# Gated cross-attention block on one core: the softmax row maximum moves from TensorE to VectorE

## The edit

The maximum is taken by VectorE alone. Per step: a reduction over the first 8 chunks and a transpose in 32x32 blocks, the same for the last 4, a reduction over both, four small copies to bring the four partition groups side by side, four small reductions to write the row maximum on every partition group, a copy that repeats it 32 times, and a block transpose that leaves it on all partitions (`max_use`, `spread_max`). The eight small matmuls of a step and ScalarE's copy of their result go. ScalarE copies the weighed values and the row sums out of PSUM (`take_w`), the normalisation reads that copy, and the next `k_use` waits for the copy. VectorE queues the second and third key remainder behind the third subtraction; ScalarE takes each third's high part right behind its exponential.

```diff
@@ -41,11 +41,14 @@
 KW = TK // KUSES
 CPK = NCH // KUSES
 R = REP * TQ
-RH = R // 2
+RB = R // 32
+EARLY = 4
+QUADS = 4
+CHAIN = 11
+LOWEST = -3.0e38
 BANKC = 2
 SB = NCH // BANKC
 SPARE = BANKC * R
-PIECE = 64
 VW = 2 * D
 HEADS4 = 4
...
@@ -145,16 +147,16 @@
         p_sb = sb("p_sb", [128, NT * F + 2 * TOK])
         pt = sb("pt", [128, 2 * NCH * R], F32R)
         ident = sb("ident", [128, 128])
-        ones = sb("ones", [128, 128])
-        ident_r = sb("ident_r", [128, 128], F32R)
         ones_r = sb("ones_r", [128, 128], F32R)
-        mx = sb("mx", [128, R], F32R)
-        negmax = sb("negmax", [128, 2], F32R)
-        shift = sb("shift", [128, R])
+        mx = sb("mx", [128, 2 * R])
+        turned = sb("turned", [128, 2 * R])
+        quad_mx = sb("quad_mx", [128, RB])
+        all_mx = sb("all_mx", [32, QUADS * RB])
+        row_mx = sb("row_mx", [128, RB])
         rs = sb("rs", [128, R])
         rs_hi = sb("rs_hi", [128, R], F32R)
         rs_lo = sb("rs_lo", [128, R], F32R)
-        rinv = sb("rinv", [128, R])
+        w_sb = sb("w_sb", [128, 2 * R])
         stats = sb("stats", [128, NT, 6])
         mv = sb("mv", [128, NT, 2])
         std = sb("std", [128, NT])
...
@@ -582,11 +580,11 @@
                 h = slice(p * REP, (p + 1) * REP)
                 nc.scalar.activation(qsh3[:, h, :], qo3[:, h, bass.ts(b, TQ)], copy).then_inc(qs_hi_ready, 1)
 
-            def take_shift(s):
-
-                act.wait_ge(shift_full, s + 1)
-                nc.scalar.activation(shift[0:CH, :].rearrange("p (h t) -> p h t", h=REP),
-                                     banks[0:CH, 0:REP, SPARE:SPARE + TQ], copy).then_inc(shift_ready, 1)
+            def take_w(s):
+
+                act.wait_ge(w_full, s + 1)
+                act.wait_ge(w_done, s + 1)
+                nc.scalar.activation(w_sb[:, :], banks[:, W_BANK, 0:2 * R], copy).then_inc(w_taken, 1)
 
             def exp_use(s, j):
 
@@ -617,18 +615,14 @@
                         split_q(b + 1, 0, g == 1)
                     else:
                         split_q(0, 0, True)
-                    take_shift(s)
-                    k_hi_use(s + 1, 0)
-                    exp_use(s, 0)
-                    k_hi_use(s + 1, 1)
-                    exp_use(s, 1)
-                    probs_hi(s, 0)
-                    k_hi_use(s + 1, 2)
-                    exp_use(s, 2)
-                    probs_hi(s, 1)
-                    probs_hi(s, 2)
+                    for j in range(KUSES):
+                        k_hi_use(s + 1, j)
+                        exp_use(s, j)
+                        probs_hi(s, j)
                     if p % 2 == 1:
                         sums_hi(s)
+                        if p == 1 or then != LAST:
+                            take_w(s)
                         continue
                     if p == 2 and then == LAST:
                         break
...
@@ -801,17 +795,33 @@
 
             def max_use(s):
 
-                dve.wait_ge(s_full, s + 1)
-                nc.vector.tensor_reduce(mx[0:CH, :], score.rearrange("p j c r -> p r j c"), AX.XY,
-                                        ALU.max).then_inc(max_ready, 1)
-
-            def neg_max(s):
-
-                dve.wait_ge(maxt_full, s + 1)
-                nc.vector.tensor_reduce(
-                    negmax[0:RH, :],
-                    banks[0:RH, 0:4, SPARE:SPARE + PIECE].rearrange("p (h i) n -> p h i n", h=2),
-                    AX.XY, ALU.max, negate=True).then_inc(negmax_ready, 1)
+                for h, (j0, j1) in enumerate(((0, EARLY), (EARLY, SB))):
+                    own = slice(h * R, (h + 1) * R)
+                    dve.wait_ge(s_full, 2 * s + (h + 1))
+                    nc.vector.tensor_reduce(mx[0:CH, own], score[:, j0:j1, :, :].rearrange("p j c r -> p r j c"), AX.XY,
+                                            ALU.max).then_inc(max_step, 1)
+                    dve.wait_ge(max_step, s * CHAIN + (2 * h + 1))
+                    nc.vector.transpose(turned[:, own], mx[:, own]).then_inc(max_step, 1)
+
+            def spread_max(s):
+
+                dve.wait_ge(max_step, s * CHAIN + 4)
+                nc.vector.tensor_reduce(quad_mx[:, :], turned[:, :].rearrange("p (h b n) -> p b h n", h=2, b=RB), AX.XY,
+                                        ALU.max).then_inc(max_step, 1)
+                dve.wait_ge(max_step, s * CHAIN + 5)
+                for q in range(QUADS):
+                    ins = nc.vector.tensor_copy(all_mx[0:32, q * RB:(q + 1) * RB], quad_mx[q * 32:(q + 1) * 32, :])
+                ins.then_inc(max_step, 1)
+                dve.wait_ge(max_step, s * CHAIN + 6)
+                for q in range(QUADS):
+                    nc.vector.tensor_reduce(row_mx[q * 32:(q + 1) * 32, :],
+                                            all_mx[0:32, :].rearrange("p (q b) -> p b q", q=QUADS), AX.X,
+                                            ALU.max).then_inc(max_step, 1)
+                dve.wait_ge(max_step, s * CHAIN + 10)
+                spread = turned[:, 0:R].rearrange("p (b n) -> p b n", b=RB)
+                nc.vector.tensor_copy(spread, row_mx[:, :].unsqueeze(2).to_broadcast([128, RB, 32])).then_inc(max_step, 1)
+                dve.wait_ge(max_step, s * CHAIN + 11)
+                nc.vector.transpose(shift, turned[:, 0:R]).then_inc(shift_ready, 1)
 
             def subtract(s, j):
 
@@ -819,7 +829,7 @@
                     dve.wait_ge(shift_ready, s + 1)
                 for_chunks = shift[0:CH, :].unsqueeze(1).unsqueeze(1).to_broadcast([CH, CPK // BANKC, BANKC, R])
                 nc.vector.tensor_tensor(third(j), score[:, j * BANKC:(j + 1) * BANKC, :, :], for_chunks,
-                                        ALU.add).then_inc(sub_done, 1)
+                                        ALU.subtract).then_inc(sub_done, 1)
 
             def row_sum(s):
 
@@ -827,14 +837,19 @@
                 nc.vector.tensor_reduce(rs[0:CH, :], p4[0:CH, :, :, :].rearrange("p j r c -> p r j c"), AX.XY,
                                         ALU.add).then_inc(rs_ready, 1)
 
-            def out_use(s, b, p, bank=W_BANK):
-
-                dve.wait_ge(w_full, s + 1)
-                nc.vector.reciprocal(rinv[:, :], banks[:, bank, R:2 * R]).then_inc(rinv_ready, 1)
+            def out_use(s, b, p, bank=None):
+
+                if bank is None:
+                    dve.wait_ge(w_taken, s + 2)
+                    src = w_sb[:, :]
+                else:
+                    dve.wait_ge(w_full, s + 1)
+                    src = banks[:, bank, 0:2 * R]
+                nc.vector.reciprocal(rinv, src[:, R:2 * R]).then_inc(rinv_ready, 1)
                 dve.wait_ge(rinv_ready, s + 1)
                 nc.vector.tensor_tensor(qo3[:, p * REP:(p + 1) * REP, bass.ts(b, TQ)],
-                                        banks[:, bank, 0:R].rearrange("p (h t) -> p h t", h=REP),
-                                        rinv[:, :].rearrange("p (h t) -> p h t", h=REP),
+                                        src[:, 0:R].rearrange("p (h t) -> p h t", h=REP),
+                                        rinv.rearrange("p (h t) -> p h t", h=REP),
                                         ALU.mult).then_inc(w_done, 1)
 
             def split_out(k):
@@ -856,7 +874,7 @@
                         for c in range(NCH):
                             v_lo_use(it * 2 + p // 2, c)
                     max_use(s + 1)
-                    neg_max(s + 1)
+                    spread_max(s + 1)
                     out_use(s, b, p)
                 if then != LAST:
                     return
...
@@ -986,7 +1006,7 @@
                                     xT[:, 0, f, :], xT[:, 1, f, :], f == 0, f == NF - 1)
                     ins.then_inc(use_full, 1)
 
-            def k_use(s, p, q, between=None):
+            def k_use(s, p, q):
 
                 if q == 2:
                     pe.wait_ge(k_done, s * KUSES + 1)
@@ -994,8 +1014,6 @@
                 dst = banks[:, K_BANKS[q], 0:KW].rearrange("p (q t) -> p q t", t=PW)
                 two = slice(q * KW // PW, (q + 1) * KW // PW)
                 for f in range(NF):
-                    if f == 2 and between is not None:
-                        between()
                     ins = three(dst, wkh[:, f, c], wkl[:, f, c], cxh[:, two, f, :], cxl[:, two, f, :],
                                 f == 0, f == NF - 1)
                 ins.then_inc(k_full, 1)
...
@@ -1048,30 +1062,10 @@
                     k = slice(c * CH, (c + 1) * CH)
                     ins = three(banks[0:CH, j, c % BANKC * R:(c % BANKC + 1) * R], k_hi[:, k], k_lo[:, k],
                                 qs_hi[:, r], qs_lo[:, r], True, True)
-                ins.then_inc(s_full, 1)
-
-            def turn_max(s):
-
-                pe.wait_ge(max_ready, s + 1)
-                for h in range(2):
-                    for i in range(2):
-                        at = i * (CH - PIECE)
-                        ins = nc.tensor.matmul(banks[0:RH, 2 * h + i, SPARE:SPARE + PIECE],
```

(66 more changed lines are left out.)

## The computation

```python
q = (query @ wq).reshape(b, tq, HQ, D)          # query = layernorm(x); HQ = 32, D = 128
k = (key @ wk).reshape(b, tk, HKV, D)           # key = value = ctx, tk = 1500, HKV = 8
v = (value @ wv).reshape(b, tk, HKV, D)
k = jnp.repeat(k, REP, axis=2)                  # REP = 4
v = jnp.repeat(v, REP, axis=2)
q = q * (1.0 / jnp.sqrt(jnp.asarray(D, q.dtype)))
scores = jnp.einsum('bqhd,bkhd->bhqk', q, k)
probs = jax.nn.softmax(scores, axis=-1)
out = jnp.einsum('bhqk,bkhd->bqhd', probs, v).reshape(b, tq, HQ * D)
x = x + jnp.tanh(g_xattn[0]) * (out @ wo)
x = x + jnp.tanh(g_ffn[0]) * ffn(layernorm(x))
```

## Baseline

| what | value |
|---|---|
| median of 3 runs | 1947.72 us (1945.66 to 1948.49) |
| profiled execution, its own time | 1952.05 us |
| its span | 1950.2 us, 32641 instructions |
| PE (TensorE matmul) | 1903.3 us busy, 98% |
| DVE (VectorE) | 1112.3 us, 57% |
| ACT (ScalarE) | 853.3 us, 44% |
| POOL (GpSimd) | 820.3 us, 42% |
| granted TensorE clock | 0.989 of full speed |

### Its profile

How to read it: one execution, slowest core, us unless ns; L and a number is a source line. 1 busy time by engine, 2 the same in 40 slices (tenths; PEclk the granted TensorE clock), 3 DMA queues, 4 the chain that set the end, 5 groups by cost and what they waited for, 6 DMA issues and landing times.

```text
span 1950.2 us, 32641 instructions
## 1 busy us (share of the span) xinstructions
PE 1903.3 (98%) x13204; PEld 1748.5 (90%) x13204; DVE 1112.3 (57%) x1205; ACT 853.3 (44%) x1373; POOL 820.3 (42%) x459
## 2 busy tenths in 40 slices
PE   7999999999999999999999999999999999998988
PEld 6889999999999999998999999999999999997755
DVE  2136666566565566565665665655665666664455
ACT  3434445353545344544444343544344544443332
POOL 3324435253635253635525263625263634434352
PEclk9999999999999999999999999999999999999988
DMA  4610101010101010103301010101010010103310
GB/s 151 223 43 21 44 0 63 0 63 0 63 0 63 0 63 0 43 11 122 146 1 64 0 63 0 63 0 63 0 63 0 22 41 21 44 1 122 117 32 19
DMA packets 21615, 90.45 MB, mean 46 GB/s; under 512 B 2938, under 2 KB 2938, under 8 KB 19012
## 3 DMA queue, kind: packets, MB, share of 16 engines
q1 hardware_dynamic: 21572, 89.83, 13.4%
HBM read 81.56 MB, written 8.26 MB: 46 GB/s over the span
## 4 chain that ended last, share of the span: by engine, by line
PE 58%; issue 21%; POOL 14%; ACT 3%; DVE 2%; DMA 2%; POOLq 0%; SPq 0%; ACTq 0%; DVEq 0%
PE banks L956 19%; PE banks L958 18%; PE banks L957 18%; POOL pt L463 10%; POOL cx_lo L432 2%; DMA stage<-wq 1%; ACT cx_hi L529 1%; POOL qs_lo L456 1%; PE banks L1069 1%; PE banks L1059 1%; ACT qs_hi L583 0%; DVE mx L805 0%; ACT p_sb L595 0%; ACT pt L600 0%; POOL wv_lo L432 0%
## 5 line engine op out<-in xcount | busy, mean ns | idle before, releaser
L463 POOL TENSOR_TENSOR pt<-p_sb,pt 125x896 fp32r<-125x896 f32 x192 | 414.4, 2173 | 769.2 <-ACT pt L600 769.2
L956 PE MATMUL banks<-wv_hi,cx_hi 128*125 128x256 f32 x1536 | 432.0, 281 | 4.7 <-DVE v_lo L799 4.7
L957 PE MATMUL banks<-wv_lo,cx_hi 128*125 128x256 f32 x1536 | 431.8, 281 | 0.0
L958 PE MATMUL banks<-wv_hi,cx_lo 128*125 128x256 f32 x1536 | 431.2, 281 | 0.0
L956 PE MATMUL banks<-cx_hi,wk_hi 128*128 128x500 f32 (+1 forms) x832 | 332.2, 399 | 0.0
L958 PE MATMUL banks<-cx_hi,wk_lo 128*128 128x500 f32 (+1 forms) x832 | 325.8, 392 | 0.0
L957 PE MATMUL banks<-cx_lo,wk_hi 128*128 128x500 f32 (+1 forms) x832 | 325.0, 391 | 0.0
L799 DVE TENSOR_TENSOR v_lo<-banks,v_hi 125x256 fp32r<-125x256 f32 x384 | 157.9, 423 | 280.3 <-ACT v_hi L575 280.2
L432 POOL TENSOR_TENSOR cx_lo<-stage,cx_hi 128x1000 fp32r<-128x1000 f32 (+2 forms) x105 | 266.2, 2580 | 75.0 <-ACT cx_hi L529 69.2
L956 PEld LDWEIGHTS banks<-wv_hi,cx_hi 128*125 128x125 f32 x1536 | 286.2, 186 | 6.7 <-DVE v_lo L799 5.5
L957 PEld LDWEIGHTS banks<-wv_lo,cx_hi 128*125 128x125 f32 x1536 | 285.8, 186 | 1.3
(11 more groups left out here) (135 smaller groups left out, 3471.3 us busy)
## 6 DMA issues: line engine op xcount, KB each, us to landing
stage<-ctx SPq DMA_DIRECT2D x96, 500.0 KB, 4.3
stage<-wq SPq DMA_DIRECT2D x8, 1024.0 KB
stage<-wo SPq DMA_DIRECT2D x8, 1024.0 KB
q_dram<-qo SPq DMA_DIRECT2D x4, 896.0 KB, 8.2
o_dram<-qo SPq DMA_DIRECT2D x4, 896.0 KB, 3.5
qo<-q_dram SPq DMA_DIRECT2D x4, 896.0 KB, 4.6
qo<-o_dram SPq DMA_DIRECT2D x4, 896.0 KB, 7.0
stage<-wk SPq DMA_DIRECT2D x2, 1024.0 KB
```

Of the source, the lines that this page charges most:

```text
L463: nc.gpsimd.tensor_tensor(third_of(pt_lo, j), third(j), third_of(pt_hi, j).bitcast(F32), ALU.subtract).then_inc(p_lo_done, 1)
L956: nc.tensor.matmul(dst, ah, bh, start=first, stop=False)
L957: nc.tensor.matmul(dst, ah, bl, start=False, stop=False)
L958: return nc.tensor.matmul(dst, al, bh, start=False, stop=last)
```

## On the chip

Change in run time: +2.1%.

The change makes the kernel slower: 1989.2 us (median of 4 runs, 1987.27 to 1993.04) against 1948.11 us (median of 4), a ratio of 1.0213 with a 95% interval of 1.0192 to 1.0234. The forecast was 1926 us. The profiled execution took 1987.27 us.

The account below looks back on a forecast made before the run. TensorE, 98% busy, was taken to bound the kernel; 65 us gained (53 plus 12) less about 43 us given back in waits made 1926 us, range 1890 to 1955.

Parts of the forecast that it names:

- The gain: On TensorE over all steps: 53 us from eight small matmuls fewer per step plus another 12 us in odd steps, 65 us.
- 53 us from the small matmuls: In each of 64 steps, removing the eight that turn and spread the maximum saves TensorE 0.83 us, 53 us in all.
- 12 us from the wait in the odd weighing: Last third of odd steps' weighing: about 0.4 us waiting for GpSimd's remainder should go, 12 us over some 31 steps.
- The place of the loss: Before the third key product in each odd step's successor, TensorE waits about 1.2 us for the first key remainder, 32 times.
- the length of the chain behind the two maxima: On VectorE, nine small dependent operations behind the two reductions and two transposes, estimated at 2.4 us.
- the forecast's 43 us given back: TensorE's waits for key remainder and values behind odd steps, 32 times: 48 us at most, 20 at least, about 43 netted.
- The first half of the chain: On VectorE, one reduction of 2.95 us becomes two reductions and two transposes, about 3.8 us.
- The strongest other side: Small VectorE operations cost full latency, chain 1 us longer, all 32 waits 2.5 us, time 1963 us; slower overall given 0.18.
- The values' wait: In each odd step's successor, a little after the key wait, TensorE waits some 0.3 us for the values, 32 times.
- Even steps hide the chain: In even steps VectorE's longer chain is hidden behind the scores and the weighing; no loss was counted there.

## Looking back

### Why the prediction was wrong

The main cause: taking the row maximum on VectorE puts a dependent chain of about 7.3 us between the row sum and the shift (1017.54 to 1024.82 us in one step), and the normalisation, the first subtraction and the first key remainder wait behind it. The keys of a step are made in three products, and the third writes the bank of the first, so it cannot start before VectorE has taken the first one's remainder. In every second step TensorE therefore stands idle ahead of its third key product, 2.14 us in a typical one, 72.5 us in all 33 such waits, and at 17 of these places it then runs 3.4 us at half clock, some 24 us more (the sum of what the 17 products took above 2.84 us). (The kernel has 64 steps; the even ones, which also make values, have this wait, since they follow the odd ones, in which the row sum delays the maximum; two of the 33 lie in odd steps.) Two runs show the first part: with only the normalisation moved behind the subtractions the kernel took 1895.2 us in place of 1989.2, and with the copies and reductions across partition groups left out 1892.55 us. A third shows the second part: with extra matmuls in the idle time, 1968.0 us.

- **The gain was right.** Forecast were 53 us from the small matmuls and 12 us from the wait in the odd weighing. Without a wait the keys of a step take 8.23 us in place of 8.67, even weighing 4.02 in place of 4.42, odd weighing 4.02 in place of 4.90, of which 0.40 is matmuls and 0.48 the wait: about 67 us over the steps. With the normalisation moved, where little of the loss is left, the kernel was 55 us faster than before (1895.2 against 1950.14).
- **The place of the loss was right, its size was not.** The forecast said that TensorE would wait for the first key remainder in each step behind an odd one, 1.2 us each. It waited 2.14 us typically, and 2.4 to 2.5 in some. The step that failed is the length of the chain behind the two maxima: 2.4 us forecast, 3.4 measured (1021.45 to 1024.82). The forecast counts nine small operations there, and the change has eleven. The reduction over both parts, the four copies and the four reductions, nine whose result is 7 numbers for each partition, took 2.5 us, near the forecast; the copy that repeats the maximum 32 times and the last block transpose, both 128x224, took 0.83 us more and, on this reading of the nine, stand in no term. The wait grew by as much as the chain, from 1.2 to 2.14 us. With the slow clock told of below, the forecast's 43 us given back became 108 (67 gained and 41 lost in the end). The first half of the chain was about right: 3.8 us forecast, 3.9 measured. The Trainium skill, "VectorE: DVE Perf Modes", section "Rules for kernel authors", says of chained operations to minimise their count; here the traces agree, since replacing eight operations by one of 0.17 us brought the wait of the third product's weight load from 2.56 us down to 0.34 us.
- **The small operations cost about what was expected.** A copy of 32x7 numbers takes 0.16 us and a reduction 0.19, with gaps of 0.01 to 0.03 us behind it. The mean of the copies is 0.20 us because 27 of the 256 took longer, mostly 0.4 to 0.5 us: each of these began while GpSimd was at a subtraction and ended 0.02 us after it. 25 of them lie in the chains ahead of the steps with the wait.
- **A term was missing: the granted clock.** The forecast counted a wait as its own length. The run with extra matmuls in the idle time shows that the idle time also costs slow matmuls afterwards: in the changed kernel 17 products of 3.9 to 4.4 us in place of 2.84, together 24 us. The Trainium skill, "TensorE: Matmul & The Clock Gate", section "Part 1: The HAM clock gate (the "warmup" mystery)", says that activity releases the throttle; that run agrees, with 21 us less for 57 us more of matmul work.
- **The strongest other side came near, in part for another reason.** It was that each small operation costs its full latency, the chain is 1 us longer, the waits grow to 2.5 us, and the time is 1963 us. The chain was 1 us longer, but 0.83 us of that are the two operations named above and not dearer small ones. With the 24 us of slow clock, which it lacked, 1963 becomes 1987, and 1989.2 was measured. It had been given too little weight, and the range up to 1955 left out the very case that it described.
- **The values' wait was overestimated**: 0.3 us forecast in even steps, 0.1 us measured (17.06 against 16.98 us, medians).
- **Even steps hide the chain**, as forecast: no row sum stands before their maximum, and the keys of the step behind them take 8.23 us.

The parts of the change that came with the maximum do no harm together. With the small matmuls back and the normalisation from the copy and the later key remainders kept, the kernel took 1943.86 us, a ratio of 0.997 to the kernel before.

### What to carry to other kernels

When work leaves the engine that bounds the kernel, list every operation of the dependent chain that takes its place, each at the duration of a row of its own size (0.15 to 0.2 us here for a handful of numbers, 0.4 us for 128x224), and follow it to the first instruction that the bounding engine waits for. Look also at what used to run in the waits of the old chain: the normalisation had filled the time in which VectorE waited for the shift, and with the whole chain on VectorE it came on top. Then ask what in that engine's queue could stand behind this instruction: here 1.9 us of normalisation that TensorE was not waiting for turned a loss of 2.1% into a gain of 2.8% by moving behind it. An idle gap of 2 us on TensorE is to be counted at more than its length when the clock may fall behind it: here 17 of 33 such gaps cost 1.4 us more on average.

### What was not expected of the hardware

The granted clock fell to half at idle gaps of 2.0 to 2.5 us (and one of 3.6 in an odd step), between stretches in which TensorE was busy, and not at each of them: 2.14 us was followed by half clock at 170 us and by full clock at 1028 us. What decides between the two is open. The clock fell late, 1.25 us after work had begun again at 1081 us, and stayed at half for 3.4 us though TensorE was busy all that time.

VectorE's smallest copies can stand still while GpSimd works. In the changed kernel 229 of the 256 copies of 32x7 numbers took 0.157 to 0.164 us; the other 27 all began during a GpSimd subtraction that had at least 0.26 us to go, and each ended 0.017 to 0.023 us after it; the longest took 3.63 us, in the chain ahead of the wait of 3.6 us. The reductions of 32x28 numbers to 32x7 did not show this: 10 began during such a subtraction, and none of these took more than 0.20 us. No run here moved GpSimd's work to test it.
